# Edge features of the staged groups: from the adjacency build to ScalarE's queue in the typed layer

**Trace summary.** One profiled execution on the slowest core, in us unless ns is written; L12 is line 12 of the kernel. 1 busy time (PEld: TensorE's weight loads), 2 busy tenths in 40 slices (PEclk: granted clock), 3 DMA queues, 4 the chain that ended last, 5 costly groups with the idle time before them and its releaser, 6 DMA issues. The chain is left out here.

```text
span 5078.4 us, 99492 instructions
## 1 busy us (share of the span) xinstructions
PE 3733.7 (74%) x38930; PEld 2726.5 (54%) x38930; DVE 3253.5 (64%) x4529; ACT 1312.5 (26%) x3164; POOL 1976.0 (39%) x2050
## 2 busy tenths in 40 slices
PE   4457855555555555545888886499998699989997
PEld 3345655555555555545777775255555244444444
DVE  7886898888888889875777666666666500230022
ACT  0015666555565555640000002100001100010000
POOL 0051277777777777745777773000000003000300
PEclk6558898988988899888999998799999799989998
DMA  9646789999999999997777775488885467656664
GB/s 311 226 104 222 275 301 341 340 340 344 340 344 334 336 342 345 344 239 237 231 229 227 225 228 123 180 306 305 302 305 203 152 203 226 198 164 203 212 191 139
DMA packets 710810, 1297.27 MB, mean 255 GB/s; under 512 B 367384, under 2 KB 512428, under 8 KB 701260
## 3 DMA queue, kind: packets, MB, share of 16 engines
q1 hardware_dynamic: 579516, 823.86, 49.4%
q10 hardware_dynamic: 60300, 314.88, 16.3%
q0 software_dynamic: 70576, 152.66, 11.4%
HBM read 814.90 MB, written 529.03 MB: 265 GB/s over the span
## 5 line engine op out<-in xcount | busy, mean ns | idle before, releaser
L1460 PE MATMUL psum<-big 128*128 128x98 bf16 x7936 | 926.0, 215 | 694.7 <-DVE big L1441 490.0
L1411 POOL DMA_INDIRECT big<-typed_msgs,big x1216 | 1149.0, 945 | 519.9 <-issue 329.2
L1460 PEld LDWEIGHTS psum<-big 128*128 128x128 bf16 x7936 | 789.7, 100 | 749.6 <-DVE big L1441 524.8
L2111 PE MATMUL psum<-big 128*128 128x512 bf16 (+1 forms) x4704 | 992.1, 373 | 82.5 <-DMA big<-adj 82.5
L1461 PE MATMUL psum<-big 128*128 128x49 bf16 x7936 | 911.8, 197 | 6.1 <-issue 6.1
L1462 PE MATMUL psum<-big 128*128 128x49 bf16 x7936 | 907.6, 190 | 0.5 <-issue 0.4
L1462 PEld LDWEIGHTS psum<-big 128*128 128x128 bf16 x7936 | 838.2, 106 | 6.8 <-issue 6.7
L1461 PEld LDWEIGHTS psum<-big 128*128 128x128 bf16 x7936 | 794.6, 100 | 0.4 <-issue 0.4
L2111 PEld LDWEIGHTS psum<-big 128*128 128x128 bf16 x4704 | 460.4, 98 | 605.8 <-DMA big<-adj 83.0
L1696 PE MATMUL psum<-big 128*128 128x192 f32 x3648 | 649.0, 334 | 120.0 <-DMA big<-typed_msgs,big 97.9
L1921 PE MATMUL psum<-big 128*128 128x416 f32 x1984 | 656.1, 494 | 63.4 <-DVE big L1955 62.3
(11 more groups left out here) (320 smaller groups left out, 2746.7 us busy)
## 6 DMA issues: line engine op xcount, KB each, us to landing
wadj<-big ACTq DMA_DIRECT2D x248, 784.0 KB
big<-wadj SPq DMA_DIRECT2D x124, 1568.0 KB, 6.9
big<-adj SPq DMA_DIRECT2D x210, 896.0 KB, 4.7
big<-staged SPq DMA_DIRECT2D x304, 384.0 KB, 4.0
staged<-big SPq DMA_DIRECT2D x60, 1920.0 KB
adj<-big ACTq DMA_DIRECT2D x62, 1568.0 KB
big<-edge_feats SPq DMA_DIRECT2D x456, 128.0 KB, 4.2
edge_feats<-in_edge_attr SPq DMA_DIRECT2D x1, 51562.5 KB, 163.3
```

The costliest lines, as they stand in the source:

```text
L1411: pool.indirect_dma_start(out=sgot4[:, c, u, 0:D], out_offset=None, in_=typed_rows, in_offset=bass.IndirectOffsetOnAxis(ap=pairs4i[:, g, u ...
L1460: pe.matmul(to[:, 0:2 * NB], lo, hi_b[:, q, t, 0:2, 0:NB], start=True, stop=False)
L2111: last = pe.matmul(ps[c % 2][:, 0:len(blocks) * P], terms_[:, k, b * D:(b + 1) * D], ring_a[:, m % RA, 0:len(blocks), s * P:(s + 1) * P], ...
```

**Timings so far.**

- time, median of 3 (lowest, highest): 5069.52 us (5068.53, 5075.18)
- profiled execution, its own time: 5080.13 us
- its span: 5078.4 us
- busy share of the span: PE, DVE, POOL, ACT: 74%, 64%, 39%, 26%
- stores to `staged`: 60 of 1920 KB and one of 1536 KB
- loads from `staged`: 304 of 384 KB, landing 4.0 us after issue (median)
- loads of edge features: 456 of 128 KB (304 in the build, 152 in the typed layer), 4.2 us
- DMA, whole span: 1297.27 MB, 710810 packets, mean 255 GB/s

**Computes.**

```python
def _L0_gnn_ref(node_feature, W_e, b_e, W_n, b_n, edge_src, edge_dst, edge_type, node_type):
    ...
    src = node_feature[edge_src]
    parts = [jax.nn.relu(node_feature)]
    for t in range(n_types):
        msg = jax.nn.relu(src @ W_e[t].T + b_e[t])
        msg = jnp.where((edge_type == t)[:, None], msg, jnp.zeros((), msg.dtype))
        parts.append(jax.ops.segment_sum(msg, edge_dst, num_segments=N))
    agg = jnp.concatenate(parts, axis=1)
    updated = jnp.zeros((N, out_dim), node_feature.dtype)
    for t in range(n_types):
        o = agg @ W_n[t].T + b_n[t]
        updated = jnp.where((node_type == t)[:, None], o, updated)
    return updated + node_feature
...
    # L1: agg = segment_sum(edge_weight[:, None] * support[col], row)
    # L2: out = segment_sum(norm[:, None] * embedding[row], col)
    # L3:
    eh = edge_feat @ weight_edge
    m = eh + h[src]
    agg = jax.ops.segment_sum(m, dst, num_segments=num_nodes)
...
    x = _layernorm(x + _L0_gnn_ref(x, ..., src, dst, edge_type_3, node_type_3), axis=-1)
    x = _layernorm(x + _L1_gnn_ref(x, ..., edge_index, edge_weight), axis=-1)
    x = _layernorm(x + _L2_gnn_ref(edge_index, x), axis=-1)
    x = _layernorm(x + _L3_gnn_ref(x, edge_attr_64, src, dst, 6250, ...), axis=-1)
```

**Change tried.** A staged row now holds the gathered 128 floats of each edge alone. The build's loads of edge features are gone, with their semaphores, and its stores are 1280 KB instead of 1920 KB. In the typed layer SyncE loads the staged rows of the 304 groups (four pieces of 512 bytes for each partition of a slot), and ScalarE issues the feature loads of all 456 groups, in a turn that also holds its two operations for each node block.

```diff
-SROW = U * ROWW
+SROW = U * D
...
-        def feats_part(sp, i, h):
-
-            c0, c1 = part(i, h)
-            if c0 == c1:
-                return
-            first = registers(mybir.EngineType.SP, start_staged, i * SPER + c0, c1 - c0, E + FRONT)
-            at_least(sp, s_sst[h], i * 16)
-            for c in range(c0, c1):
-                sp.dma_start(sgot4[:, c, :, D:ROWW], edge_feats[bass.ds(first[c - c0], GE), :]
-                             .rearrange("(p u) r -> p u r", u=U)).then_inc(s_sfeat[h], 16)
-
...
             sp.wait_ge(s_sgot[h], i * (16 * full(h) * U) + 16 * (c1 - c0) * U)
-            sp.wait_ge(s_sfeat[h], i * (16 * full(h)) + 16 * (c1 - c0))
...
-                    feats_part(sp, i, 1)
                     store_part(sp, i, 0)
                     if i + 1 < GB // 2:
                         load_pairs(sp, i + 1, 1)
-                        feats_part(sp, i + 1, 0)
...
-                                    out=sgot4[:, c, u, 0:D], out_offset=None, in_=typed_rows,
+                                    out=sgot4[:, c, u, :], out_offset=None, in_=typed_rows,
...
-        got, at = cut(at, QG * SROW)
+        got, at = cut(at, QG * U * ROWW)
...
+        def loads_of(pos):
+
+            return 1 + is_staged(pos)
+
         def loaded_by(i, pos):
-            return i * (16 * TURN // QG) + 16 * (pos // QG + 1)
+
+            return 16 * (i * sum(loads_of(p) for p in range(pos % QG, TURN, QG)) + sum(loads_of(p) for p in range(pos % QG, pos + 1, QG)))
...
-                        if pos % Q == 0:
-                            first = registers(mybir.EngineType.SP, start_of, g0 + pos, Q, E + FRONT)
+                        if not is_staged(pos):
+                            continue
                         slot_free(sp, s_mm, g0 + pos, QG)
-                        if is_staged(pos):
-                            sp.dma_start(got[:, h * SROW:(h + 1) * SROW],
-                                         staged[bass.ds(i * (STAGED * P) + staged_before(pos) * P, P), :]
-                                         ).then_inc(s_feat[h], 16)
-                        else:
-                            sp.dma_start(got4[:, h, :, D:ROWW], edge_feats[bass.ds(first[pos % Q], GE), :]
-                                         .rearrange("(p u) r -> p u r", u=U)).then_inc(s_feat[h], 16)
+                        sp.dma_start(got4[:, h, :, 0:D],
+                                     staged[bass.ds(i * (STAGED * P) + staged_before(pos) * P, P), :]
+                                     .rearrange("p (u r) -> p u r", u=U)).then_inc(s_feat[h], 16)
...
-                def self_row(n):
+                def self_relu(n):
                     at_least(act, s_xT4, n)
-                    act.activation(xst4, X[:, bass.ds(n * D, D)], ACT.Relu).then_inc(s_xs4, 1)
+                    act.activation(xst4, X[:, n * D:(n + 1) * D], ACT.Relu).then_inc(s_xs4, 1)
+
+                def self_turned(n):
                     act.wait_ge(s_xT4, n + 1)
                     at_least(act, s_o4, n)
                     act.copy(xT4, ps[6][:, 0:P]).then_inc(s_xTe4, 1)
-                in_steps(act, NB, self_row)
+
+                def turn(i, own_):
+                    g0 = i * TURN
+                    for pos in range(TURN):
+                        h = pos % QG
+                        if pos % Q == 0:
+                            first = registers(mybir.EngineType.Activation, start_of, g0 + pos, Q, E + FRONT)
+                        j, r = divmod(pos, OWN_EVERY)
+                        if j < own_ and r == 0:
+                            self_relu(i * OWN + j)
+                        slot_free(act, s_mm, g0 + pos, QG)
+                        act.dma_start(got4[:, h, :, D:ROWW], edge_feats[bass.ds(first[pos % Q], GE), :]
+                                      .rearrange("(p u) r -> p u r", u=U)).then_inc(s_feat[h], 16)
+                        if j < own_ and r == 5:
+                            self_turned(i * OWN + j)
+                in_own_turns(act, turn)
```

More of the change, by code:

```diff
@@ L1266, in build @@
         s_pairs_in = sems("s_pairs_in", 2)
-        s_sfeat = sems("s_sfeat", 2)
         def pair_groups(i, h):
@@ L1376, in _ @@
                 load_pairs(sp, 0, 1)
-                feats_part(sp, 0, 0)
                 for i in range(GB // 2):
```

**Outcome.** New time over old: 0.9767, so faster.

| | before | after |
|---|---|---|
| time, median of 8 (lowest, highest) | 5069.9 us (5067.49, 5075.18) | 4953.9 us (4948.49, 4955.24) |
| profiled execution, its own time | 5080.13 us | 4948.45 us |
| its span | 5078.4 us | 4946.7 us |
| DMA, whole span | 1297.27 MB, 710810 packets | 1217.61 MB, 827550 packets |

The kernel is faster: ratio 0.9767, 95% interval 0.9757 to 0.9778, or 116.0 us between the medians.

A forecast was written before the change was run, and what follows sets the result against it. The prediction took the DMA engines to bound the build, with VectorE next, and GpSimd to pace the typed layer. From 5070 us it took 150 for the build and added 25 for the typed layer: about 4945 us, range 4895 to 5015.

The forecast's parts named there:

- The DMA engines are the limit of the build: Build before the change: DMA engines busy 1.00 of the time at 341 GB/s, VectorE next at 357 of 400 us.
- some 230 us of DMA time: Build: about 80 MB of loads and stores removed, at 341 GB/s, more than the 156.9 us VectorE loses.
- VectorE becomes the limit, and GpSimd's gathers keep up: Build after the change: VectorE's wait nearly vanishes, and GpSimd's 89.9 us of waits for staged stores shrink too.
- the 150 us I counted: Build: gain from VectorE's 156.9 us wait, 20 us allowed to remain, 15 us more outside 800 to 2200 us.
- 25 us for later landings in the typed layer: Typed layer: charge for the same bytes in smaller pieces and 304 more transfers, DMA share rising from 0.79 to 0.85-1.
- The way to a slower kernel: Typed layer: small pieces saturate DMA engines or ScalarE's queue, adding some 200 us, about 5120 us; chance of slower 0.07.

**Why the prediction was right, and which step of it failed.**

**Main cause.** The build ends with the later of two chains: VectorE's products, held by ScalarE's adjacency stores, and GpSimd's gathers, held by SyncE's stores of the gathered rows. Before, both ran beside DMA engines that were full (share 1.00), lost 182.1 and 142.7 us in waits for stores, and ended 3.4 us apart. The change takes 5,120 feature pieces of 256 bytes and a third of the stores of gathered rows out of each of the build's 31 steps. The DMA share falls to 0.89, and the waits to 3.9 and 24.5 us. Now GpSimd, with 1.245 us for each of 1216 gathers, ends last. Its chain went from 1645.0 to 1538.6 us. The step from its last gather to the typed layer's first went from 37.2 to 11.0 us: before, ScalarE's last stores landed at 2314.9 us, just ahead of that gather at 2316.7, and after, at 2141.6 us, while GpSimd still worked. Together this is 132.6 us of the build; the typed layer lost 2.1, the profiled executions differ by 131.7, and the medians by 116.0.

The DMA time says the same. Added up from the trace's packets over the build, transfers took 1640 us of all 16 engines before, in a build of 1684 us, and 1353 us after. Beside them stand GpSimd's own work of 1514 us (its 1216 gathers) and VectorE's of 1452 us (its loop in a run in which it never waited for TensorE). Only before was the DMA time clearly the largest of the three. With the build's feature loads put back alone it is 1531 us, with stores of 192 floats for each row alone 1438 us. These halves add 178 and 85 us, so that both together would make some 1616 us, near the 1640 of before. As long as only one is back, most of the gain stays: 4973.53 us with the loads put back into a tile that nothing reads, 4982.47 us with the wide stores and no loads, 5076.63 us with both, where the kernel before took 5077 to 5079 us.

**"The DMA engines are the limit of the build": right.** Shown by putting back either half, and by a run that sent ScalarE's stores earlier in the kernel before, bytes unchanged: VectorE's wait fell from 182.1 to 23.8 us, GpSimd's rose from 142.7 to 218.4, and the kernel took 5142.91 us instead of 5076.55. The prediction priced the relief by bytes at some 230 us of DMA time; the packets give 287 us (1640 less 1353). The small pieces cost more than their bytes: putting the loads back added 178 us, where 39.8 MB at the 341 GB/s it used make 117. ScalarE's queue is not a road of its own. The Trainium skill, "DMA: Bandwidth & Descriptors", section "Issuing engines are not separate DMA queues", says that DMAs run on the same 16 engines whichever engine starts them. The trace agrees: in that run VectorE, held by ScalarE's stores, lost 158.3 us of wait and GpSimd, held by SyncE's, got 75.7 us more, at a DMA share of 0.98.

**"VectorE becomes the limit, and GpSimd's gathers keep up": wrong, the step that failed.** It took VectorE, busy 357 of 400 us in the build, for the engine next in line. But GpSimd was: its 305 gathers in that stretch took 288 us, and with 0.3 us of issue each they make 380 us. VectorE's loop gained more than the 150 us I counted (1642.3 to 1458.7 us, 183.6 us), and GpSimd could not follow: a step costs it 49.8 us against VectorE's 46.8. I looked at GpSimd's waits, which did shrink, and not at the sum of its work. It ended 80.7 us after VectorE, some 55 us by its own work (1514 us against 1459) and most of the rest by one wait of 21.1 us for a store, behind VectorE's last product. The gap before the typed layer grew from 41.9 to 93.0 us; that took back 51 us. With a quarter of the gathers left out and ScalarE's stores sent earlier the gap was 18.3 us and the kernel took 4890.3 us, so it is GpSimd that holds the end.

**"25 us for later landings in the typed layer": too high.** It grew by 2.1 us, and with the typed layer's part of the change alone the kernel took 0.9998 of the time before. GpSimd's gathers and their issue (604.1 and 183.0 us) fill that stage, so DMA engines at 0.92 instead of 0.79 cost nothing.

**The sum.** It was 150 less 25, about 125 us; the terms measured were 183.6 less 51.1 for the build, 132.5 us, and 2.1 lost in the typed layer: 130.4 us in the profiled executions. The forecast of 4945 us stands 9 us from 4953.9 in part by luck: the build's gain was counted some 17 us too high, because the time GpSimd took back was missing, the charge for the typed layer 23 us too high, and the two errors offset each other. The way to a slower kernel, a typed layer longer by a quarter, did not come near.

**Not all of VectorE's wait was lack of DMA time.** With stores of 192 floats for each row and no feature loads it waited 116.3 us at a DMA share of 0.92; with the same bytes, ScalarE's large store sent first and its last one a batch earlier, it waited for nothing, and the kernel took 4954.27 us. Without that, SyncE's store of gathered rows was issued 0.8 to 6.1 us ahead of the one ScalarE waits for, in every half of a step from 870 to 2050 us. The kernel before shows the same, 5.8 to 8.9 us ahead, so its 182.1 us may hold both. How much of them was this and how much full engines stays open, since the two act through the same wait. The time of the kernel before did not hang on it alone: with ScalarE's stores sent earlier VectorE hardly waited there, and the build ended 57 us later.

**What to carry to other kernels.**

Before counting on a stage's gain, add up the busy and issue time of every engine that must finish in it: the stage falls back to the longest chain that is left, which need not be the one that stops waiting. Where two chains share full DMA engines, reordering can just move the wait from one to the other, as it did here; taking bytes or small pieces out relieved both. Where the engines are not full, look at what is issued just ahead of the store that somebody waits for.

**What the runs showed of the hardware.**

- The price of a piece depends on its size. Mean time of one packet on its DMA engine in the build, from the trace's packets between 900 and 2000 us: 256 bytes 19 ns, 1024 bytes 52 ns, 2048 bytes 89 ns, 3072 bytes 127 ns; that is 13.6, 19.7, 23.0 and 24.2 bytes a ns. (The first two are loads, the others stores; 256 and 3072 bytes are from the kernel before, 2048 from that after, 1024 from the feature loads put back without gaps.) The Trainium skill, "DMA: Bandwidth & Descriptors", section "Why small descriptors are slow (HBM only)", puts the overhead of a 256-byte descriptor on an internal bus at 27%, and names descriptor metadata as a second cost without a share. Here packets of 256 bytes move 44% fewer bytes a ns than those of 3072, so the measured loss is larger than the 27%.
- A high DMA share is not a wait. With the build's feature loads put back in pieces of 1024 bytes the share was 0.96 and VectorE lost 4.7 us; with stores of 192 floats for each row and no loads it was 0.92 and VectorE lost 116.3 us, and with these stores and ScalarE's sent earlier it was 0.94 and VectorE lost nothing.
- The last gathers of the build are slow. Packets of 4096 bytes of gathered rows took 210 ns on average from 900 to 2000 us and 1118 ns from 2100 to 2135 us, when of the engines only GpSimd worked, and 1057 ns from 2142 to 2180 us, when ScalarE's last stores had landed too. GpSimd waited 21.1 us there for one store. With ScalarE's stores sent earlier in the kernel before they took 223 ns from 2120 to 2260 us, with GpSimd alone at work, and 1086 ns from 2310 to 2350 us. In the kernel before, with all engines at work, they took 978 ns from 2200 to 2250 us, and GpSimd waited 31.6 us for one store. So it goes with the last groups and not with what runs beside them. By the code many of these are filler, since the count of groups is a worst case; that this is the cause was not tried.
- TensorE's granted clock in the build went, as a mean from 900 to 1300 us, from 0.90 to 1.00 (full, 2.4 GHz) as its waits for ScalarE of up to 8.7 us went away, and one of its products from 215 to 206 ns. It gained nothing: TensorE only waited longer for VectorE (403.5 us from 800 to 2200 us before, 487.4 us from 800 to 2060 us after). From 2100 to 2180 us, where TensorE had nothing to do, the clock was 0.50 (1.2 GHz).
